# Decoder block on one core: order and depth of the expert tile steps, spread of the last row transfers, longer warm-up

### What does this kernel compute?

```python
def _layernorm(x, eps=1e-5):              # no gain, no shift
    m, v = mean(x, -1), var(x, -1)
    return (x - m) / sqrt(v + eps)

# self-attention: q = LN(x Wq^T), k = LN(x Wk^T) per head, scaled, causal softmax, Wo, bo
# cross-attention: q from x, k and v from ctx, rotary positions, softmax, Wo, bo
# experts (hidden 512):
logits = einsum('th,eh->te', x, router_w)
topk_logits, topk_idx = top_k(logits, 2)
probs = softmax(topk_logits)
combine = zeros((T, 8)).at[arange(T)[:, None], topk_idx].add(probs)
hmid = gelu(einsum('th,efh->etf', x, w1) + b1, approximate=False)
y = einsum('etf,ehf->eth', hmid, w2) + b2
out = einsum('eth,te->th', y, combine)

x = _layernorm(x + self_attention(x))
x = _layernorm(x + cross_attention(x, ctx))
x = _layernorm(x + experts(x))
```

### Which lines change?

- 60 warm-up matmuls instead of 32 at the start.
- The rows of the last three batches (16 indirect DMAs), which went out two or four per quarter, go out one per tile step, in steps 4 to 19, each behind that step's store of results (`late_send`).
- The second layer of a tile runs one step later while tiles overlap the quarters, with a third buffer for the gelu's output (`hact`) in `pT`; one extra second layer after the quarters brings it back to the old distance.
- Within a quarter ACT does the tile's copy and gelu ahead of the blocks' drains, and ahead of the roots and the exponential of the routing; DVE does its tile work in the middle of the quarter instead of at its end.
- The second table of tiles is made over five steps instead of two, and turned and taken two steps later.

```diff
@@ -38,7 +38,7 @@
 ROW_BUFFERS, OUT_BUFFERS, W1_BUFFERS = 7, 3, 4
 ROWS_AHEAD, W1_AHEAD = 4, 2
 CHUNKS = 11
-WARM = 32
+WARM = 60
 
 
 
@@ -85,6 +85,11 @@
 TILES_AT = NG * BLOCKS + EXP_AT - 1
 EARLY = QUARTERS - TILES_AT
 FRONT_COUNTED, FRONT_ORDERED, FRONT_TURNED, FRONT_TAKEN = 129, 132, 133, 134
+
+
+SENDS_AT = 4
+LATE_SENDS = tuple((last, c) for last in sorted(BATCHES) if 4 * last + PLACE_AT[last >= LATE] >= TILES_AT + SENDS_AT
+                   for c in range(NT * BATCHES[last] * TOPK))
 
 
 def block_at(q, at):
@@ -289,7 +294,10 @@
         within_batch = xflat[:, 3 * P:3 * P + CLASSES * NE * NE].rearrange("p (m a b) -> p m a b", m=CLASSES, a=NE)
         assert 3 * P + CLASSES * NE * NE <= 2 * KC * T
         hpre = qkn[:, 0]
-        hact = qkn[:, 1]
+
+        def hact(j):
+            return (qkn[:, 1, 0], qkn[:, 1, 1], pflat[:, 2048:2048 + F])[j % 3]
+
 
         def halves(group):
 
@@ -910,7 +918,7 @@
                     pe.wait_ge(biased, j - 1)
                 for c in range(FC):
                     w = w2s[:, c, bass.ds(e, 1), :].rearrange("p o f -> p (o f)")
-                    ins = pe.matmul(moe_bank(2, j)[:, 0:E], hact[:, j % 2, c * P:(c + 1) * P], w,
+                    ins = pe.matmul(moe_bank(2, j)[:, 0:E], hact(j)[:, c * P:(c + 1) * P], w,
                                     start=(c == 0), stop=(c == FC - 1))
                 ins.then_inc(y_pe, 1)
 
@@ -972,13 +980,14 @@
                     fold_bias()
                 elif q == FRONT_TURNED:
                     turn_table(0)
-                second_layer(q - TILES_AT - 2)
-
+                second_layer(q - TILES_AT - 3)
+
+            second_layer(EARLY - 3)
             for j in range(EARLY, TILES + 2):
                 first_layer(j - 1)
                 turn_tile(j)
                 second_layer(j - 2)
-                if j == EARLY + 3:
+                if j == EARLY + 5:
                     turn_table(1)
 
         @block.scalar
@@ -1169,9 +1178,9 @@
                 if not 0 <= j < TILES:
                     return
                 act.wait_ge(hpre_ready, j + 1)
-                if j >= 2:
-                    act.wait_ge(y_pe, j - 1)
-                act.activation(hact[:, j % 2], hpre[:, j % 2], ACT.Gelu).then_inc(hact_ready, 1)
+                if j >= 3:
+                    act.wait_ge(y_pe, j - 2)
+                act.activation(hact(j), hpre[:, j % 2], ACT.Gelu).then_inc(hact_ready, 1)
 
             for q in range(QUARTERS):
                 r = q % 4
@@ -1181,11 +1190,17 @@
                 elif r == 2:
                     square(block_at(q, SQUARE_AT))
                 elif r == 3:
-                    seed_roots(block_at(q, CHAIN_AT), block_at(q, ROOT_AT))
+                    if q < TILES_AT:
+                        seed_roots(block_at(q, CHAIN_AT), block_at(q, ROOT_AT))
                     drain_onT(block_at(q, PROJECT_AT))
                 drain_pv(group_at(q, WEIGH_AT))
                 weights(group_at(q, EXP_AT), 0)
                 weights(group_at(q, EXP_AT), 1)
+                turn_out(q - TILES_AT)
+                if r == 3 and q >= TILES_AT:
+                    seed_roots(block_at(q, CHAIN_AT), block_at(q, ROOT_AT))
+                    exp_gap(routed_at(q, RANK_AT))
+                gelu(q - TILES_AT - 1)
                 if r == 0:
                     drain_qk(block_at(q, QK_AT), 0)
                     drain_x2T(block_at(q, LN_AT))
@@ -1203,9 +1218,8 @@
                         drain_turned("kT", block_at(q, TURN_K), 1)
                 else:
                     drain_x1T(block_at(q, TURN_X1))
-                    exp_gap(routed_at(q, RANK_AT))
-                turn_out(q - TILES_AT)
-                gelu(q - TILES_AT - 1)
+                    if q < TILES_AT:
+                        exp_gap(routed_at(q, RANK_AT))
                 if q < 2:
                     square_first(q)
                 elif q == 3:
@@ -1668,6 +1682,10 @@
                     ins = dve.tensor_tensor(rowid[:, o], r[:, bass.ds(e + COL_ID, 1)], aside[:, j:j + 1], ALU.add)
                 ins.then_inc(rowid_ready, 1)
 
+            def tile_steps(q):
+                finish_tile(q - TILES_AT - 4)
+                add_first_bias(q - TILES_AT - 1)
+
             for q in range(QUARTERS):
                 r = q % 4
                 if q == FRONT_TAKEN:
@@ -1679,17 +1697,20 @@
                     scale_heads(block_at(q, SCALE_AT))
                     choose_first(routed_at(q, FIRST_AT))
                     rotate(block_at(q, QK_AT), 0)
+                    tile_steps(q)
                 elif r == 1:
                     maxima(group_at(q, SCORE_AT), 0)
                     maxima(group_at(q, SCORE_AT), 1)
                     moments_of(block_at(q, MOMENTS_AT))
                     choose_second(routed_at(q, SECOND_AT))
+                    tile_steps(q)
                     take_logits(block_at(q, LOGITS_AT))
                     rotate(block_at(q, QK_AT + 1), 1)
                 elif r == 2:
                     maxima(group_at(q, SCORE_AT), 0)
                     divide(block_at(q, OUT_AT), 0)
                     maxima(group_at(q, SCORE_AT), 1)
+                    tile_steps(q)
                     divide(block_at(q, OUT_AT), 1)
                     variances(block_at(q, VAR_AT))
                     for t in range(NT):
@@ -1729,8 +1751,6 @@
                     order_tiles(1)
                     lay_columns(1)
                     widen_columns(0)
-                finish_tile(q - TILES_AT - 3)
-                add_first_bias(q - TILES_AT - 1)
 
 
             n_norm, n_sum = counting(1), counting(1)
@@ -1794,6 +1814,7 @@
                 if place is not None:
                     take_group_roots(*place)
 
+            finish_tile(EARLY - 4)
             finish_tile(EARLY - 3)
             for j in range(EARLY - 1, TILES):
                 add_first_bias(j)
@@ -1801,11 +1822,13 @@
                 finish_tile(j - 1)
                 if j == EARLY:
                     count_begun()
+                elif j == EARLY + 1:
                     order_tiles(CLASSES)
-                elif j == EARLY + 1:
+                elif j == EARLY + 2:
                     lay_columns(CLASSES)
+                elif j == EARLY + 3:
                     widen_columns(1)
-                elif j == EARLY + 3:
+                elif j == EARLY + 5:
                     take_table(1)
                 measure_at(j)
             finish_tile(TILES - 1)
@@ -1945,18 +1968,19 @@
                 for last in BATCHES:
                     nt, t0 = batch_tiles(last)
                     j = q - (4 * last + PLACE_AT[last >= LATE])
-                    if not 0 <= 2 * j < nt * TOPK and not (q == QUARTERS - 1 and 0 <= j):
+                    if not 0 <= 2 * j < nt * TOPK or (last, 0) in LATE_SENDS:
                         continue
                     if j == 0:
                         pool.wait_ge(place_ready, batch_index(last) + 1)
                         pool.wait_ge(cw_ready, batch_index(last) + 1)
                     if j == 0 and batch_index(last) == 0:
                         pool.wait_ge(pads_out, PADS_DONE)
-                    ends = nt * TOPK if q == QUARTERS - 1 else min(2 * j + 2, nt * TOPK)
                     u = group_at(q + 1, SCORE_AT)
                     if u is not None:
                         pool.wait_ge(scores_pe, NG * u[0] + u[1] + 1)
-                    for c in range(2 * j, ends):
+                    elif q >= TILES_AT:
+                        pool.wait_ge(xsT_pe, q - TILES_AT + 1)
+                    for c in range(2 * j, 2 * j + 2):
                         apart(pool)
                         pool.indirect_dma_start(
                             out=xs_dram,
@@ -1964,6 +1988,21 @@
                             in_=rows_all[:, t0 + c // TOPK, :], in_offset=None
                             ).then_inc(scattered_front if batch_index(last) < FRONT_BATCHES else scattered_rest, 16)
 
+            def late_send(j):
+
+                if not 0 <= j - SENDS_AT < len(LATE_SENDS):
+                    return
+                last, c = LATE_SENDS[j - SENDS_AT]
+                _, t0 = batch_tiles(last)
+                pool.wait_ge(place_ready, batch_index(last) + 1)
+                pool.wait_ge(cw_ready, batch_index(last) + 1)
+                pool.wait_ge(xsT_pe, j + 1)
+                apart(pool)
+                pool.indirect_dma_start(
+                    out=xs_dram,
+                    out_offset=bass.IndirectOffsetOnAxis(ap=posi[:, batch_index(last), c:c + 1], axis=0),
+                    in_=rows_all[:, t0 + c // TOPK, :], in_offset=None).then_inc(scattered_rest, 16)
+
             def store_tile(j):
                 if not 0 <= j < TILES:
                     return
@@ -1980,16 +2019,18 @@
                     add_bias(block_at(q, MAXT_AT + 4))
                 mask(group_at(q, EXP_AT), 0)
                 mask(group_at(q, EXP_AT), 1)
+                store_tile(q - TILES_AT - 4)
```

(5 more changed lines are left out.)

### What does the profiler show before the change?

One profiled execution on the slowest core, in us unless ns is written; L12 is line 12 of the kernel. 1 busy time (PEld: TensorE's weight loads), 2 busy tenths in 40 slices (PEclk: granted clock), 3 DMA queues, 4 the chain that ended last, 5 costly groups with the idle time before them and its releaser, 6 DMA issues.

```text
span 1128.1 us, 29538 instructions
## 1 busy us (share of the span) xinstructions
PE 1038.2 (92%) x10963; PEld 771.5 (68%) x10963; DVE 720.4 (64%) x1642; ACT 602.4 (53%) x1032; POOL 291.8 (26%) x399
## 2 busy tenths in 40 slices
PE   7899999999999999999999999888869799999994
PEld 4556666666677666676666666554658699999983
DVE  4755666666577777777787877784334544446766
ACT  4566776776666556566566556554434122222335
POOL 1144232223223300000313131322354422222221
PEclk9999999999999999999999999997998999999997
DMA  4137545644651000100101010102345667689884
GB/s 152 49 151 240 178 139 166 206 145 133 210 166 31 22 11 12 49 11 21 37 26 42 21 46 8 41 12 85 124 134 163 190 204 219 209 263 312 265 287 160
DMA packets 96378, 139.29 MB, mean 123 GB/s; under 512 B 11408, under 2 KB 69136, under 8 KB 95984
## 3 DMA queue, kind: packets, MB, share of 16 engines
q1 hardware_dynamic: 89616, 114.99, 32.2%
q0 software_dynamic: 6624, 22.42, 5.5%
HBM read 76.56 MB, written 60.29 MB: 121 GB/s over the span
## 4 chain that ended last, share of the span: by engine, by line
PE 73%; DVE 9%; issue 7%; ACT 4%; DVEq 3%; another core or an unknown queue 3%; DMA 1%; ACTq 0%
PE PS L663 11%; PE PS L684 10%; PE PS L897 6%; PE PS L913 6%; PE PS L633 6%; PE PS L741 5%; PE PS L737 5%; PE PS L808 4%; PE PS L755 4%; PE PS L782 3%; PE PS L640 2%; PE PS L771 2%; DVEq L440 2%; ACT pT L1040 2%
## 5 line engine op out<-in xcount | busy, mean ns | idle before, releaser
L1333 DVE TENSOR_REDUCE part<-PS 128x6 f32<-128x768 f32 (+1 forms) x256 | 270.1, 1087 | 118.1 <-PE PS L640 84.6
L1040 ACT ACTIVATE pT<-PS 128x768 f32<-128x768 f32 (+1 forms) x256 | 221.0, 915 | 108.0 <-PE PS L663 95.9
L663 PE MATMUL PS<-big 32*128 32x256 f32 (+1 forms) x2048 | 134.9, 376 | 24.8 <-issue 14.9
L1899 POOL TENSOR_SCALAR_AFFINE_SELECT pT<-pT 128x512 f32<-128x512 f32 x128 | 84.5, 661 | 277.5 <-ACT pT L1040 273.8
L897 PE MATMUL PS<-x1T,big 128*128 128x128 f32 x1136 | 143.4, 281 | 10.6 <-ACT x1T L1165 10.6
L897 PEld LDWEIGHTS PS<-x1T,big 128*128 128x128 f32 x1136 | 141.8, 197 | 15.7 <-ACT x1T L1165 12.1
L663 PEld LDWEIGHTS PS<-big 32*128 32x128 f32 x2048 | 96.9, 186 | 67.2 <-issue 64.4
L913 PE MATMUL PS<-w2s,qkn 128*128 x568 | 137.5, 385 | 5.2 <-ACT qkn L1174 4.5
L684 PE MATMUL PS<-pT,vaug 128*32 128x256 f32 (+1 forms) x2048 | 126.0, 363 | 7.7 <-ACT big L1091 2.1
L913 PEld LDWEIGHTS PS<-w2s,qkn 128*128 128x128 f32 x568 | 103.3, 192 | 20.1 <-issue 8.6
L1973 POOL DMA_INDIRECT p_dram<-sq,rowid x71 | 69.9, 984 | 177.4 <-DVE rowid L1668 125.5
(11 more groups left out here) (214 smaller groups left out, 1589.0 us busy)
## 6 DMA issues: line engine op xcount, KB each, us to landing
big<-w SPq DMA_DIRECT2D x71, 512.0 KB
xs_dram<-zrow SPq DMA_DIRECT2D x24, 1496.0 KB, 9.6
vaug<-xs_dram SPq DMA_DIRECT2D x71, 136.0 KB
xin<-xT SPq DMA_DIRECT2D x16, 256.0 KB, 2.8
xb<-x SPq DMA_DIRECT2D x16, 256.0 KB, 11.3
w2s<-w POOLq DMA_DIRECT2D x1, 4096.0 KB, 14.0
xin<-ctxT SPq DMA_DIRECT2D x16, 256.0 KB, 2.7
rows_all<-p_dram SPq DMA_DIRECT2D x8, 512.0 KB
```

The costliest lines, as they stand in the source:

```text
L663: ins = pe.matmul(o, keys, a[r0:r1, 0, g, q0:T], start=True, stop=True)
L1040: act.activation(pT[:, k % 2, 2 * half:2 * half + 2, 0:wide], src, ACT.Exp).then_inc((exp_a, exp_b)[half], 1)
L1333: dve.tensor_reduce(dst, src, AX.X, ALU.max, negate=True).then_inc((max_a, max_b)[half], 1)
L1899: pool.affine_select(d, d, [[0, 2], [0, 2], [1, P]], ALU.is_ge, 0.0, base=0, channel_multiplier=-1).then_inc(masked, 1)
```

### What were the times without the change?

| | |
|---|---|
| time, median of three | 1127.64 us |
| time of the profiled execution | 1129.88 us |
| its span in the trace | 1128.1 us |
| PE busy | 1038.2 us (92%) |
| DVE busy | 720.4 us (64%) |
| ACT busy | 602.4 us (53%) |
| POOL busy | 291.8 us (26%) |
| chain that ended last | PE 73%, DVE 9%, issue 7%, ACT 4% |

### What did the forecast say?

TensorE bounds the tiles-only stretch (155 us, unchanged); savings come before it, so nearly all reach the end. 6.5 + 3 + 1.5 + 1.5 = 12.5 us gave 1115 us, range 1103 to 1126.

### Faster or slower?

New time over old: 0.9837, so faster.

The changed kernel takes 1109.65 us (1108.36 to 1112.07), against 1128.33 us for the kernel before in the same comparison: a ratio of 0.9837, 95% interval 0.9815 to 0.986. By the ratio that is 18.4 us less, by the two medians 18.7. The kernels of the experiments were each timed beside the kernel before on their own chip; what a part is worth is worked out from the ratios, at 1128.33 us. The profiled execution's span is 1106.7 us.

The account below looks back on a forecast made before the run.

Parts of the forecast that it names:

- The term for the bursts: 805 to 905 us: two TensorE gaps behind transfer bursts and slow matmuls cost 13 us; one transfer per step returns 6.5.
- The term for the deeper second layer and the tile work in front: 805 to 905 us: smaller TensorE waits on copy and gelu shrink, 3 us of the remaining 11 us of gaps.
- The warm-up's term: Kernel start: idle time filled until the first projection, whose eight matmuls (6.11 us) take some 1.5 us less.
- The term for laying out the second table over five steps: Second table's layout, steps 5.43 us apart: ordering in five steps gives back about 1.5 us over two steps.
- The way to the slow side: Sixteen steps sharing GpSimd's queue: stores land later, VectorE waits, gaps of 0.8 us each, 1131 us; slower: 0.08.

### Why was the prediction right, and which of its steps were not?

**The direction and the place held.** The forecast was 1115 us (1103 to 1126), from TensorE's idle time and lowered clock between 805 and 905 us, in front of a stretch that TensorE fills. The kernel before took 1128.33 us in the comparison and the changed one 1109.65. In that stretch TensorE's busy time rose from 79.45 to 90.36 us and its clock from 0.91 to 0.98, and what was won there reached the end: the result store of tile 25 is issued at 921.79 us instead of 944.35, 22.6 us earlier, and the profiled spans differ by 21.4 us (1106.7 against 1128.1), a little more than the medians' 18.7. Of those 22.6 us 5.5 were there ahead of the tiles: tile 0's first layer ends at 800.70 us instead of 806.20. The longer warm-up accounts for some 2.4 of them. Another piece is chance: from 760 to 768 us the profile before has clocks of 0.54 and 0.61 and the one after 1.00, and the kernel with the transfers put back, whose program is the changed kernel's up to there, has 0.50 from 760 to 764. From tile 0's first layer to tile 25's, where the change acts, the profiles show 130.4 us before and 113.4 after.

**The main cause is the spread of the last batches' transfers, together with the order of the tile work.** With the transfers put back into their bursts and all else kept, the kernel took 1127.15 us, 0.9975 of the kernel before: 15.6 of the 18.4 us were gone. With the tile work of ScalarE and VectorE alone put back to the end of each quarter it took 1122.48 us, 0.9944: 12.1 us gone. The profiles agree in the stretch itself: from tile 0's first layer to tile 25's it takes 128.9 us in the one and 126.2 in the other, against 113.4. The two parts lean on each other. While GpSimd issues indirect DMAs one behind the other, TensorE's completion signals come up to 7.6 us late, and ScalarE, VectorE and SyncE wait for them whatever their own order is. Without such bursts the next limit is VectorE's bias, which stood in its program behind a block's residual. So the transfers alone, added to the kernel before, gave 5.8 us (1124.0 us, 0.9949), and everything but the transfers gave 2.8 us. What holds the signals is not shown, nor how the 12.1 us divide between ScalarE's order and VectorE's.

**The term for the bursts was right in mechanism, and too small for what the part is worth within the change.** The prediction took the two longest gaps and their half-speed matmuls, 13 us, and expected half of it back, 6.5 us. Spreading the transfers alone gives 5.8 us; as part of the change it is worth 15.6. The prediction named the thing that ScalarE waited for only as something outside the engines; it was TensorE's own signal, late. Over the first 24 tiles the first layers' signals were late by 21.6 us in the kernel before and by 11.4 us after. Four bursts of four in place of sixteen single transfers, same bytes, cost 6.0 us (1115.94 us, 0.989) and brought delays of 3.0 to 4.6 us back.

**The term for the deeper second layer and the tile work in front, 3 us for both, was the step that failed.** The order is worth 12.1 us and the depth nothing that the runs can tell: with the second layer at its old distance and only two gelu buffers the kernel took 1110.98 us, a ratio of 0.9834 against 0.9837. Gelu's waits for the bias between 795 and 905 us were 49.6 us without the order and 12.7 with it. The prediction counted only TensorE's idle time left over from the long gaps, and added the terms as if each stood alone. No error hid another: the parts were worth more together than it allowed, so the forecast lies 5.4 us above the measured time.

**The warm-up's term, 1.5 us, was a little small.** The eight matmuls of the first projection took 3.67 us instead of 6.11, so 2.4 us less on the chain; with 32 matmuls again the whole kernel took 1113.16 us, 2.5 us more, with overlapping intervals.

**The term for laying out the second table over five steps, 1.5 us, was not tried alone.** In the traces the steps that carry it took 5.4 to 5.5 us before, and at most 4.8 after; the order and the transfers act on the same steps. Two kernels with spread transfers and the old order, one of them with the table in five steps, the longer warm-up and GpSimd's store further ahead, took 0.9932 and 0.9949 of the kernel before: 1.9 us for the three together, with overlapping intervals, which leaves little for the table.

**The way to the slow side came in part, and small.** It said that stores would wait behind transfers in sixteen steps and cost 0.8 us in each. A pair of one transfer and one store per step does delay TensorE's signals, by 0.1 to 2.1 us in steps 13 to 19, and the seven steps from tile 12's first layer to tile 19's take 4.1 us each on the mean, against 3.73 without transfers: 0.4 us a step, part of it perhaps the table's. In the earlier steps the blocks' work sets the pace as well, and the price can't be read. What is left of the overlap's idle time is largely elsewhere: one gap of 4.92 us in front of a block's transposes (838.45 us in the trace after), which wait for ScalarE's normalised rows.

```profile
836.06 0.69 DVE L1658 TENSOR_TENSOR qkn<-PS,b1T 128x512 f32<-128x512 f32 x1 [0.41 <-issue]
...
836.78 0.63 ACT L1183 ACTIVATE qkn<-qkn 128x512 f32<-128x512 f32 x1 [2.34 <-DVE qkn L1658]
...
837.32 1.08 ACT L1155 ACTIVATE rows_all<-y,shift,chain 128x256 f32<-128x256 f32 x2
...
838.45 1.11 PE L718 MATMUL PS<-ident,rows_all 128*128 128x128 f32 x4 [4.92 <-ACT rows_all L1155]
```

The roots that ScalarE's normalisation needs were ready at 833.83 us; here it is the block that waits behind the tile's bias and gelu in front of it.

### What carries over to other kernels?

When several engines wake within a tenth of a microsecond after waits that the profile calls remote, look at whose signal they share and compare it with that engine's recorded end: a burst of indirect DMAs just before is the suspect, and spreading them one per step is cheap to try: here the last seven steps that carried them took 3.7 to 4.8 us each, against 3.73 without. When two causes bound the same stretch, taking one away shows the other; size such parts by taking each back from the full change as well as by adding each alone. Where several engines work through two interleaved jobs in program order, put the work that feeds the busiest engine ahead of work that may wait for it: that was worth 12.1 us here, a deeper pipeline stage with a third buffer nothing.

### What did the runs show of the hardware that was not expected?

- TensorE's semaphore updates can come long after the recorded end of the instruction while GpSimd issues indirect DMAs back to back: 7.62 us after tile 5's first layer and 5.57 us after tile 13's in the kernel before; 4.57 us in a burst of four transfers with two stores behind them; 4.28 us among three transfers and three stores by turns, one every 1.3 to 1.5 us; under 0.02 us with one indirect DMA per step of 3.73 us. In the first of these delays updates by ScalarE (839.76 us) and VectorE (842.56 us) went through, while three of TensorE's, of the first layer, the transposes and the second layer, all came between 846.62 and 846.76 us, with the completions of an indirect store. What holds them is open.
- The granted clock reads 1.00 in the profile from 5 to 15 us of the kernel before, where the eight matmuls of the first projection take 6.11 us; the same eight take 3.67 us when 60 matmuls precede them, with a pause of 0.49 us. Those 60 start 0.107 us apart at first and 0.056 us apart at the end, and there too the column reads 1.00. The durations and the spacing, not the clock column, show the slower of the two levels (1.2 and 2.4 GHz) there. The Trainium skill, TensorE: Matmul & The Clock Gate, in Seeing it yourself, warns that the clock's events in a trace have been seen to be unreliable; this trace agrees, by 6.11 against 3.67 us.
